# Feed-forward weights split by GpSimd straight into resident tiles

**Trace summary.** One profiled execution on the slowest core, in us unless ns is written; L12 is line 12 of the kernel. 1 busy time (PEld: TensorE's weight loads), 2 busy tenths in 40 slices (PEclk: granted clock), 3 DMA queues, 4 the chain that ended last, 5 costly groups with the idle time before them and its releaser, 6 DMA issues. The chain is left out here.

```text
span 4812.2 us, 104854 instructions
## 1 busy us (share of the span) xinstructions
PE 4366.0 (91%) x36986; PEld 3374.0 (70%) x36986; DVE 2767.1 (58%) x5395; ACT 2201.2 (46%) x3132; POOL 2293.1 (48%) x1272
## 2 busy tenths in 40 slices
PE   4687988989999899999999999779999997999997
PEld 1355876767777677777777777557777785777776
DVE  5463336768777677787778778554344432343333
ACT  4331116767777677777777777321111111111111
POOL 1042008979789697987979798320000010122112
PEclk9687998999999999999999999889999998999999
DMA  6355559999999999999999999660001032015000
GB/s 228 122 175 187 217 197 359 340 315 339 303 351 329 312 341 319 354 323 346 341 328 346 308 366 328 246 227 27 27 27 53 27 123 83 27 40 178 26 27 27
DMA packets 365540, 1038.93 MB, mean 216 GB/s; under 512 B 47588, under 2 KB 145892, under 8 KB 295782
## 3 DMA queue, kind: packets, MB, share of 16 engines
q1 hardware_dynamic: 327318, 905.28, 55.0%
q0 software_dynamic: 38096, 132.14, 7.4%
HBM read 859.03 MB, written 178.26 MB: 216 GB/s over the span
## 5 line engine op out<-in xcount | busy, mean ns | idle before, releaser
L906 POOL TENSOR_TENSOR unit<-unit,mask 128x1536 f32<-128x1536 f32 x512 | 1591.1, 3131 | 252.1 <-DMA unit<-in_bias 152.1
L1085 DVE CUSTOM_DVE_ANT_0 unit<-score_ps,unit 128x1024 f32<-128x1024 f32 x1024 | 1213.9, 1222 | 556.1 <-PE score_ps L957 505.1
L1028 ACT ACTIVATE unit<-unit,neg_max 128x2048 f32<-128x2048 f32 x512 | 1027.4, 2007 | 18.7 <-DVE neg_max L1092 18.7
L972 PE MATMUL turn_ps<-eye,unit 128*128 128x128 f32 x8192 | 1017.5, 278 | 1.2 <-ACT probs_t L1035 0.9
L972 PEld LDWEIGHTS turn_ps<-eye,unit 128*128 128x128 f32 x8192 | 925.4, 143 | 97.4 <-issue 28.4
L1035 ACT COPY probs_t<-turn_ps 128x512 f32<-128x512 f32 x1280 | 719.7, 584 | 426.4 <-PE turn_ps L972 426.4
L957 PE MATMUL score_ps<-k_stack,q_stack 128*128 128x512 f32 x2048 | 748.3, 476 | 107.0 <-DMA k_stack<-k_dram 97.6
L991 PE MATMUL out_ps<-probs_t,v_tile 128*32 128x128 f32 x16384 | 553.2, 276 | 0.4 <-ACT inv_t L1041 0.4
L1099 DVE COPY probs_t<-turn_ps 128x512 f32<-128x512 f32 x768 | 521.0, 685 | 17.9 <-PE turn_ps L972 17.5
L957 PEld LDWEIGHTS score_ps<-k_stack,q_stack 128*128 128x128 f32 x2048 | 358.5, 195 | 240.9 <-issue 199.5
L991 PEld LDWEIGHTS out_ps<-probs_t,v_tile 128*32 128x32 f32 x16384 | 416.7, 109 | 86.8 <-issue 86.7
(11 more groups left out here) (216 smaller groups left out, 4208.5 us busy)
## 6 DMA issues: line engine op xcount, KB each, us to landing
unit<-in_bias SPq DMA_DIRECT2D x512, 1024.0 KB, 8.1
mask<-mask_dram SPq DMA_DIRECT2D x128, 512.0 KB, 6.3
q_stack<-q_dram SPq DMA_DIRECT2D x512, 64.0 KB, 4.3
k_stack<-k_dram SPq DMA_DIRECT2D x128, 256.0 KB, 16.1
mask_dram<-mask_bf SPq DMA_DIRECT2D x32, 512.0 KB, 3.5
x2t<-x2t_dram SPq DMA_DIRECT2D x16, 1024.0 KB, 7.8
q_dram<-qk_parts SPq DMA_DIRECT2D x32, 512.0 KB, 2.8
k_dram<-qk_parts SPq DMA_DIRECT2D x32, 512.0 KB, 2.7
```

Source lines behind the costliest of these rows:

```text
L906: nc.gpsimd.tensor_tensor(unit[u][:, 0:POOLED], unit[u][:, 0:POOLED], mask[r % 2][:, 0:POOLED], ALU.add).then_inc(unit_masked, 1)
L972: last = nc.tensor.transpose(at[:, kk * P:(kk + 1) * P], src[:, keys], keep.eye[:])
L1028: nc.scalar.activation(unit[u][:], unit[u][:], ACT.Exp, bias=neg_max[:, u:u + 1], accum_out=total[:, t, h:h + 1]).then_inc(exp_done, 1)
L1085: nc.vector.tensor_tensor_reduce(out=unit[u][:, cols], in0=score_ps[half][:], in1=unit[u][:, cols], scale=1.0, scalar=LOWEST, op0=ALU.add, ...
```

**Starting point.**

- median of 3 runs: 4821.43 us (4804.6 to 4828.49)
- the profiled execution: 4813.73 us, span 4812.2 us
- TensorE busy: 4366.0 us (91%)
- VectorE busy: 2767.1 us (58%)
- ScalarE busy: 2201.2 us (46%)
- GpSimd busy: 2293.1 us (48%)
- granted TensorE clock, mean: 0.946
- DMA: 1038.93 MB, mean 216 GB/s

**Task.**

```python
def reference(...):
    x = low_rank_safety_update(x)            # layer 0: x + strength * ((x @ basis) @ basis.T[:, :R] @ resp_w.T + biases)
    x = rotate_pairs(x, theta, phi)          # layer 1
    # layer 2: transformer block, 16 heads of 32, S = 2048, D = 512
    h = _ln(x) * (1.0 + scale) + shift       # scale, shift from the timestep
    q, k, v = h @ Wq + bq, h @ Wk + bk, h @ Wv + bv
    scores = q @ k.T / sqrt(32) + attention_bias      # attention_bias: (2, 16, 2048, 2048) float32
    ctx = softmax(where(mask, -inf, scores)) @ v
    x = x + (ctx @ Wo + bo)
    h = _ln(x) * g2 + beta2
    x = x + (gelu2(h @ W1 + b1) @ W2 + b2)   # gelu2(t) = t * sigmoid(1.702 t); W1 (512, 2048), W2 (2048, 512)
    # layer 3: one of 8 experts for each of the 2 sequences
    h = gelu(x @ Wi[expert] + bi[expert])    # Wi (8, 512, 2048)
    r = h @ Wo3[expert] + bo3[expert] + x    # Wo3 (8, 2048, 512)
    return layernorm(r) * gamma[expert] + beta[expert]
```

**Change tried.** The Wo parts are made in the constants stage. Attention no longer touches weights: GpSimd only masks. The parts of W1 and W2 are made in the mixing stage, and those of each expert in the last group that uses the weights before: GpSimd loads a raw 128x512 piece by DMA into one of two small tiles, casts it into the high resident tile and subtracts into the low one. Each quarter of a weight is four such pieces. In the expert stage gamma and beta are held for one sequence and loaded again between the two.

```diff
--- before.py
+++ after.py
@@ -49,6 +49,8 @@
 FC = FF // P
 QUARTERS = 4
 QF = FF // QUARTERS
+PARTS = QF // P
+RAWS = 2
 HG = 4
 NHG = H // HG
 QB = 256
@@ -162,6 +164,7 @@
         mod = sb("mod", [P, B])
         strength = sb("strength", [P, B])
         wraw = sb("wraw", [P, C, D])
+        wo_part = [sb(f"wo_part{w}", [P, C, D], F32R) for w in range(2)]
         pool_mean = [k.ps(ctx, f"mean_ps{b}", [P, D]) for b in range(B)]
         coef_ps = [k.ps(ctx, f"coef_ps{n}", [P, 2, R]) for n in range(2)]
         small_ps = k.ps(ctx, "small_ps", [P, 512])
@@ -182,7 +185,7 @@
         ada_ps_ready, row_ready, row_taken = k.sem("ada_ps_ready"), k.sem("row_ready"), k.sem("row_taken")
         vtv_ready, vtv_taken, respt_ready, respt_taken = (k.sem(n) for n in ("vtv_ready", "vtv_taken", "respt_ready", "respt_taken"))
         a1_ready, a1_taken, g_ready = k.sem("a1_ready"), k.sem("a1_taken"), k.sem("g_ready")
-        w_loaded, w_split, w_low = k.sem("w_loaded"), k.sem("w_split"), k.sem("w_low")
+        w_loaded, w_split, w_low, wo_stored = k.sem("w_loaded"), k.sem("w_split"), k.sem("w_low"), k.sem("wo_stored")
 
         row = lambda ap: ap.rearrange("(a n) -> a n", a=1)
         bc = lambda ap, n: row(ap).to_broadcast([P, n])
@@ -249,14 +252,19 @@
                 nc.gpsimd.affine_select(out=keep.eye[:], in_=keep.eye[:], compare_op=ALU.not_equal, fill=1.0,
                                         base=0, pattern=[[-1, P]], channel_multiplier=1).then_inc(eye_ready, 1)
 
-                for n, src in enumerate((i.Wq, i.Wk, i.Wv)):
+                for n, src in enumerate((i.Wq, i.Wk, i.Wv, i.Wo)):
+                    high, low = (keep.w_hi[:, n], keep.w_lo[:, n]) if n < 3 else (wo_part[0][:], wo_part[1][:])
                     if n:
                         pool.wait_ge(w_low, n)
                     pool.dma_start(wraw[:], src.rearrange("(c p) n -> p c n", p=P)).then_inc(w_loaded, 16)
                     pool.wait_ge(w_loaded, 16 * (n + 1))
-                    nc.gpsimd.tensor_copy(keep.w_hi[:, n], wraw[:]).then_inc(w_split, 1)
+                    nc.gpsimd.tensor_copy(high, wraw[:]).then_inc(w_split, 1)
                     pool.wait_ge(w_split, n + 1)
-                    nc.gpsimd.tensor_tensor(keep.w_lo[:, n], wraw[:], keep.w_hi[:, n].bitcast(F32), ALU.subtract).then_inc(w_low, 1)
+                    nc.gpsimd.tensor_tensor(low, wraw[:], high.bitcast(F32), ALU.subtract).then_inc(w_low, 1)
+                pool.wait_ge(w_low, 4)
+                for w in range(2):
+                    pool.dma_start(scr.wo[w].rearrange("(c p) n -> p c n", p=P), wo_part[w][:].bitcast(F32)).then_inc(wo_stored, 16)
+                pool.wait_ge(wo_stored, 32)
 
             @block.vector
             def _(dve):
@@ -786,9 +794,6 @@
         total, inv_total = sb("total", [P, 2, HG]), sb("inv_total", [P, 2, HG])
         inv_t = [sb(f"inv_t{t}", [P, P]) for t in range(2)]
         ctx_out = [sb(f"ctx_out{t}", [P, P]) for t in range(2)]
-        w32 = sb("w32", [P, D])
-        whr, wlr = sb("whr", [P, D], F32R), sb("wlr", [P, D], F32R)
-        expert = sb("expert", [1, B], I32)
         score_ps = [k.ps(ctx, f"score_ps{n}", [P, HALF]) for n in range(2)]
         turn_ps = [k.ps(ctx, f"turn_ps{n}", [P, 512]) for n in range(T_BANKS)]
         out_ps = k.ps(ctx, "out_ps", [P, 512])
@@ -805,8 +810,7 @@
         inv_ready, inv_turned, inv_spread = (k.sem("at_" + n) for n in ("inv_ready", "inv_turned", "inv_spread"))
         pv_quarter, normed = k.sem("at_pv_quarter"), k.sem("at_normed")
         ctx_stored = [k.sem(f"at_ctx_stored{t}") for t in range(2)]
-        idle, pool_idle = k.sem("at_idle"), k.sem("at_pool_idle")
-        w_loaded, w_high, w_low, w_stored, e_loaded = (k.sem("at_" + n) for n in ("w_loaded", "w_high", "w_low", "w_stored", "e_loaded"))
+        idle = k.sem("at_idle")
 
         bias_rows = i.bias.rearrange("b h q s -> (b h q) s")
 
@@ -885,18 +889,6 @@
 
             @block.gpsimd
             def _(pool):
-                pool.dma_start(expert[:], i.expert.rearrange("(a n) -> a n", a=1)).then_inc(e_loaded, 16)
-                pool.wait_ge(e_loaded, 16)
-                chosen = [pool.value_load(expert[0:1, b:b + 1], min_val=0, max_val=E - 1) for b in range(B)]
-                wide = lambda ap: ap.rearrange("r (n c) -> (r n) c", c=D)
-                experts_in, experts_out = i.Wi.rearrange("e r (n c) -> (e r n) c", c=D), i.We.rearrange("e r c -> (e r) c")
-                ROWS = D * FF // D
-                sources = [(wide(i.W1), None, scr.w1, 0), (i.W2, None, scr.w2, 0)]
-                for b in range(B):
-                    sources += [(experts_in, chosen[b], scr.wi, b), (experts_out, chosen[b], scr.we, b)]
-                jobs = [(src, pick, dst, b, part) for src, pick, dst, b in sources for part in range(2)]
-                jobs.append((i.Wo, None, scr.wo, 0, None))
                 def masking(g, r, h):
                     s = g * NB + r
                     u = (r % 2) * HG + h
@@ -905,36 +897,10 @@
                         pool.wait_ge(m_loaded[r % 2], (s // 2) * 16 + 16)
                     nc.gpsimd.tensor_tensor(unit[u][:, 0:POOLED], unit[u][:, 0:POOLED], mask[r % 2][:, 0:POOLED], ALU.add).then_inc(unit_masked, 1)
 
-                def group(g):
+                with pool.Fori(0, B * NHG) as g:
                     for r in range(NB):
-                        job = jobs[r] if r < len(jobs) else None
-                        if job is not None:
-                            src, pick, dst, b, part = job
-                            rows = P if part is not None else D // NHG // B
-                            at = g * 2 * P + part * P if part is not None else g * rows
-                            frm = at if pick is None else pick * ROWS + at
-                            to = b * ROWS + at if part is not None else at
-                            done = g * len(jobs) + r
-                            pool.dma_start(w32[0:rows], src[ds(frm, rows), :]).then_inc(w_loaded, 16)
                         for h in range(HG):
                             masking(g, r, h)
-                            if h == 2 and 0 < r <= len(jobs):
-                                pool.wait_ge(w_stored, (g * len(jobs) + r) * 32)
-                                pool.sem_inc(pool_idle, 1)
-                            if job is not None and h == 2:
-                                pool.wait_ge(w_loaded, done * 16 + 16)
-                                pool.sem_inc(pool_idle, 1)
-                                nc.gpsimd.tensor_copy(whr[0:rows], w32[0:rows]).then_inc(w_high, 1)
-                        if job is not None:
-                            pool.wait_ge(w_high, done + 1)
-                            nc.gpsimd.tensor_tensor(wlr[0:rows], w32[0:rows], whr[0:rows].bitcast(F32), ALU.subtract).then_inc(w_low, 1)
-                            pool.wait_ge(w_low, done + 1)
-                            pool.sem_inc(pool_idle, 1)
-                            for w, tile in enumerate((whr, wlr)):
-                                pool.dma_start(dst[w][ds(to, rows), :], tile[0:rows].bitcast(F32)).then_inc(w_stored, 16)
-                with pool.Fori(0, B * NHG) as g:
-                    group(g)
 
             @block.tensor
             def _(pe):
@@ -1140,22 +1106,53 @@
 
 
 
-def load_quarter(pool, keep, w1, w2, at, q, freed=None):
-    if freed:
-        freed(q, 0)
-    for w in range(2):
-        wide = w1[w][at:at + FF].rearrange("(c p n) x -> p c n x", p=P, n=FF // D)
-        pool.dma_start(keep.w1[w][:, :, q * QF:(q + 1) * QF].bitcast(F32), wide[:, :, q, :]).then_inc(keep.w1_loaded[q], 16)
-    if freed:
-        freed(q, 1)
-    for w in range(2):
-        rows = w2[w][at + q * QF:at + (q + 1) * QF].rearrange("(f p) n -> p f n", p=P)
-        pool.dma_start(keep.w2[w][:, q * QF // P:(q + 1) * QF // P, :].bitcast(F32), rows).then_inc(keep.w2_loaded[q], 16)
+class Weights:
+    def __init__(self, nc, pool, keep, n, w1, w2):
+        self.nc, self.pool, self.keep, self.n, self.w1, self.w2 = nc, pool, keep, n, w1, w2
+    def load(self, second, q, part):
+        t = part % RAWS
+        if part >= RAWS:
+            self.pool.wait_ge(self.keep.w_ready[second], (self.n * QUARTERS + q) * PARTS + part - RAWS + 1)
+        elif second:
+            self.pool.wait_ge(self.keep.w_ready[0], (self.n * QUARTERS + q) * PARTS + PARTS - RAWS + part + 1)
+        elif self.n or q:
+            self.pool.wait_ge(self.keep.w_ready[1], (self.n * QUARTERS + q - 1) * PARTS + PARTS - RAWS + part + 1)
+        self.pool.dma_start(self.keep.raw[t][:], (self.w2 if second else self.w1)(q, part)).then_inc(self.keep.raw_loaded[t], 16)
+    def split(self, second, q, part):
+        done = (self.n * QUARTERS + q) * PARTS + part
+        t = part % RAWS
+        if second:
+            high, low = (self.keep.w2[w][:, q * PARTS + part, :] for w in range(2))
+        else:
```

(89 more changed lines are left out.)

**After the run.** The kernel now needs 1.2% more time.

| | before | after |
|---|---|---|
| median of 4 runs | 4817.97 us (4804.6 to 4828.49) | 4875.61 us (4859.4 to 4880.39) |
| profiled execution, span | 4812.2 us | 4878.7 us |
| ratio, 95% interval | | 1.0115 (1.008 to 1.015) |
| DMA | 1038.93 MB | 938.26 MB |
| GpSimd busy | 2293.1 us | 2151.1 us |

The change made the kernel slower by 1.15%, some 55 us. The median of the kernel before now includes a fourth run. The kernel after moved 100 MB less and kept GpSimd less busy.

The account below looks back on a forecast made before the run. The prediction took attention as bound by TensorE, with DMA saturated at group changes and while mixing loads parts. It summed -8 (attention) + 2 (mixing) + 18 (barrier) - 6 (easier start) = +6 us, 4827 us, range 4798 to 4853.

Parts of the forecast that it names:

- a whole group of slack: nothing: Expert stage, refill of the weights between the two sequences: it has a whole group of slack, so it costs nothing.
- +18 us, less 6 for an easier start: End of gated stage: GpSimd's refill ends near 4003, the barrier holds the expert stage back 18 us; 6 us return.
- The 6 us: Start of the expert stage: two broadcasts fewer and no weight traffic there give back 6 us.
- Attention: -8 us: Attention's group changes: without splits and some 75 MB of traffic, about 1 us at each of 7 changes, 8 with the start.
- the rival named in the forecast: Key loads at group changes and mixing's first half speed up, 3 us a change, 2 us a group: 4795 us; faster 0.17.
- Mixing: +2 us: Mixing: traffic halves, but GpSimd needs 18 to 20 us a group against 21 us a group before, nearly the same pace: +2 us.

Follow-up runs that it names:

- the five kernels with edits: Kernel after the change with finish moved (ratio 1.0087), half the first refill behind the barrier (1.0063), both (1.001), both plus attention's old weight work (1.0055), both plus padded tile (0.9983).

**Why the prediction was wrong.**

**The outcome.** The forecast was no real change, 4827 us (4798 to 4853); the kernel took 4875.61 us, a ratio of 1.0115. The main cause is two stalls of TensorE that come from where GpSimd's refill of the resident weights, now by splitting, stands among its other work. At the gated stage's end the barrier waited for the refill, and the handover to the expert stage grew from 24.0 to 56.1 us. Between the two sequences the refill held back the finished output, SyncE's queue held back the next tokens behind its store, and the expert stage grew from 790.8 to 819.7 us. With the output's finish by gamma and beta moved ahead of the last quarter of that refill, and half of the first refill moved behind the barrier, the two stretches took 793.0 (expert stage) and 18.3 us (handover), and the kernel 1.001 (0.9986 to 1.0034) times its time before, with every split still done beside TensorE's late stages.

**Refill between the sequences: "a whole group of slack: nothing".** This step failed, and it was the larger miss, some 26 us. The slack was judged by the first use of the weights, and for the weights it was right: TensorE never waited for a part. But GpSimd's instructions run in order, and behind the refill stood the finish of group 3, the multiplication by gamma and addition of beta that complete the output of the first sequence's last group: it began at 4483.09 us, as the last split ended. SyncE's queue ran in order too: the load of the tokens of group 5 went out at 4494.94 us, right behind the store of that output at 4493.78, and TensorE needs these tokens within group 4: there it waited 25.3 us. The store went out 50 us behind the load of the residual before it in SyncE's queue; in the kernel before it was 18 us. With only the finish moved ahead of the last quarter of the refill it was 23 us, TensorE's wait was gone, and the expert stage took 793.9 us, not 819.7.

**The barrier: +18 us, less 6 for an easier start.** The mechanism was right and the term too small: the handover grew by 32.1 us. The mis-sized part is the piece, a load and a split, put at 2.6 us, with a quarter of both weights at 25 us. Measured are 3.2 us from one split piece to the next in the steady part and 28.7 us a quarter: the whole refill ran from 3906.8 to 4021.5 us, where the forecast had 3903 to 4003. The waits for the first piece of each half quarter, when no other is in flight, were 1.5 to 2.4 us, about what the forecast had left for them. Not in it were a gap of 0.64 us ahead of each load that waits for a tile to come free, two in each half quarter, and 0.2 to 1.1 us of waiting for the fourth piece. Together they make 1.9 us a half quarter, some 15 us over the refill, which covers the 14 us by which the handover grew beyond the term. By the 22.2 us that the forecast read for TensorE's quarter, the lag grows by 6.5 us a quarter.

The 6 us are borne out, but at another place: from the start of the expert stage's first product (ex_fp) to the start of the first that adds into its output (ex_acc) it took 23.8 us before the change, 17.3 after it, and 15.1 to 18.0 in the five kernels with edits. In the handover itself, with half of the refill behind the barrier, 18.3 to 20.0 us were measured, 4 to 6 less than before the change. What there is due to fewer broadcasts and what to missing transfers of parts isn't shown.

**Attention: -8 us.** This term can't be told wrong. With the old weight work put back into attention, the ratio rose from 1.001 to 1.0055, some 22 us, give or take 17; 8 us lie inside that, and so does the rival named in the forecast, which had 3 us more at each change of group. The traces of one attention code differ by up to 31 us in this stage (2316.1 to 2347.1 us), so the pair of traces before and after, with its 17 us, could not have shown it alone.

**Mixing: +2 us.** Too small: the stage took 179.2 us after the change and 186.7 to 191.3 us in the five kernels with edits, though their mixing is the same code, against 175.2 before. In the window of 3100 to 3150 us the DMA share fell from 1.04 to 0.77, and the stage was no shorter for it. Between 3150 and 3200 us it rose from 0.65 to 0.77. Two of VectorE's operations whose tensors all lie in SBUF took longer. These are its groups in the kernel before and in the kernel with the finish moved and half of the first refill behind the barrier (after the bar: busy us, mean ns):

```profile
L1323 DVE TENSOR_TENSOR ctx_t<-ctx_in,ctx_t 128x512 fp32r<-128x512 f32 x28 | 27.2, 1030 | 2.7 <-ACT ctx_t L1292 2.7
...
L1334 DVE TENSOR_TENSOR x_mix<-mix_op,x_in 128x512 f32<-128x512 f32 x32 | 22.1, 691 | 57.4 <-PE mix_op L1271 47.0 <-DMA x_dram<-x_mix 10.4
...
L1343 DVE TENSOR_SCALAR xn<-x_mix,mv,rstd 128x512 f32<-128x512 f32 x32 | 19.1, 598 | 1.2
```

```profile
L1322 DVE TENSOR_TENSOR ctx_t<-ctx_in,ctx_t 128x512 fp32r<-128x512 f32 x28 | 35.0, 1309 | 0.0
L1342 DVE TENSOR_SCALAR xn<-x_mix,mv,rstd 128x512 f32<-128x512 f32 x32 | 28.7, 898 | 1.2
...
L1333 DVE TENSOR_TENSOR x_mix<-mix_op,x_in 128x512 f32<-128x512 f32 x32 | 22.1, 689 | 54.7 <-PE mix_op L1270 54.4
```

The normalisation (xn) went from 598 to 898 ns; right after the change, without the edits, it took 779 ns. The subtraction that makes the low part of the context (ctx_t) went from 1030 to 1309 ns, but took 968 ns right after the change, where the stage was 8 to 12 us shorter than in the kernels with edits. The addition with one operand in PSUM (x_mix) stayed at 690 ns, and the statistics of the norm, which read one tensor from SBUF, at 695 ns. The Trainium skill, page "SBUF — State Buffer", section "Who interferes with whom", says that VectorE and GpSimd share one pair of ports under an exclusive lock, and that a VectorE operation with at most one SBUF input and outside the two-port modes isn't touched. The x_mix row agrees, and so do the statistics. By the same section a tensor_scalar such as the normalisation can run in a two-port mode and is then touched; its row agrees if it did, which no trace shows. No run took the splits out of mixing, so that they caused this growth is argued, not shown, and why the same mixing code took 179.2 us once and 186.7 to 191.3 us otherwise stays open.

**Gated stage: not in the sum.** It took 745.0 us, not 738.7. The splits in its last group aren't the reason: between 3550 and 3600 us GpSimd did nothing, and the products stood at 394 to 395 ns there too. What grew is the first product, fd_fp, from a median of 389 to 394 ns and a busy time of 379.8 to 385.2 us; the second, fd_acc, stayed (379.9 and 380.2 us). Making one 8-byte tile 128 bytes long brought the stage down to 736.4 us, but by speeding up fd_acc, while fd_fp stayed at 385.0 us. So tile addresses can move this stage by as much as it grew, but that they caused this growth isn't shown.

**The sum.** By stretches of the two traces: +32.1 and +28.9 for the handover and the expert stage, +6.3 gated, +4.0 mixing, -17.1 attention, and +12.3 ahead of attention; 66.5 us, the whole difference of the spans, where the medians of the runs differ by 57.6. The 28.9 are 25.8 that moving the finish gave back and 3.1 that stayed. The last stretch is scatter as far as the runs show, since kernels with the same constants stage reached attention between 716.7 and 732.8 us.

**What to carry to other kernels.**

When work with a deadline is put into an engine's program, look not only at who needs its result, but at what stands behind it on that engine, and at what stands behind those results in the queues of the others: here what was held back was the load of the next tokens, issued by SyncE, and with it TensorE. A stage that ends in a barrier ends with its slowest engine, so a refill of what the next stage needs late is better started ahead of the barrier and finished behind it. Time such work by the pitch from one piece to the next, with the gap before each issue and the waits for the loads that nothing covers (3.2 us here), not by the sum of its busy times (2.5 us of load issue, cast and subtraction).

**What the hardware showed that was not expected.**

Matmuls of one shape ran at a median of 389 or 394 ns depending on where tiles lay: with a tile of 8 bytes made 128 bytes long, fd_acc went from 394 to 389 ns and the gated stage from 745.0 to 736.4 us. It isn't the clock: from 3650 to 3700 us the granted clock was 1.00 in both kernels and GpSimd idle, and the medians of fd_acc were 394 and 389 ns.

GpSimd's gap ahead of a raw load, behind the split that frees its tile, was 0.30 us in mixing, where the load's address is constant, and 0.64 us in the two refills, where it comes from a register:

```profile
3067.35 0.56 POOL L1124 DMA_DIRECT2D w_raw<-in_W  x1 [0.30 <-POOL w L1137]
...
3999.47 0.55 POOL L1124 DMA_DIRECT2D w_raw<-in_Wi  x1 [0.64 <-POOL w L1137]
```

That the register is the reason isn't shown; it is what differs in the code.
